# Heads of attention staged on 66 rows, with q and k split on chip and stored in two lumps

## The diff under test

- The negated maximum goes to qz rows 64 and 65 against ones in kz rows 64 and 65; both score matmuls read 66 rows (before: 96 for the maxima, 128 for the scores). Rows 66 to 127 are neither cleared nor read. Since `max_scores` now reads rows 64 and 65 too, they are zeroed before each use of a slot, so once more in slot 0 ahead of group 3.
- `part_hi` and `part_lo` hold all 1024 tokens, in the space of `probs`, in place of two alternating tiles; ScalarE and VectorE no longer wait for stores. Each half of 512 tokens is stored by two DMAs.
- The clearings of slots 0 and 1 are issued first, that of slot 2 after the rotations have ended.

```diff
--- before.py
+++ after.py
@@ -65,6 +65,8 @@
 OUT_START = 12
 NEG_LAG = 2
 STAGE_DMAS = 5
+HEAD_ROWS = 4 * DK
+B_ROWS = HEAD_ROWS + 2
 SLOTS = 3
 
 
@@ -223,6 +225,9 @@
         probs_flat = probs[:, :, :, :].rearrange("p b h n -> p (b h n)")
         att_flat = att[:, :, :].rearrange("p t d -> p (t d)")
 
+        part_hi = probs[:, 0, :, :].bitcast(F32R)
+        part_lo = probs[:, 1, :, :].bitcast(F32R)
+
         attT = probs_flat[:, U * W_ROW:U * W_ROW + N]
 
         attT_first = rows[:, :, :].rearrange("p t r -> p (t r)")[:, 0:N]
@@ -254,8 +259,6 @@
         rope_c = front_sb("rope_c", [P, 2, 2 * D])
         rope_s = front_sb("rope_s", [P, 2, 2 * D])
         qk_rot = front_sb("qk_rot", [P, 2, 2 * D])
-        part_hi = front_sb("part_hi", [P, 2, 4 * P], F32R)
-        part_lo = front_sb("part_lo", [P, 2, 4 * P], F32R)
         front.close()
         qz.append(sb("qz2", [P, 2, HG, HALF], F32R))
         kz.append(sb("kz2", [P, 2, HG, HALF], F32R))
@@ -381,13 +384,18 @@
                     sp.dma_start(w_in_sb[:, :, 0:2 * D], w_in_rows[:, :, 0:2 * D]).then_inc(s_wqk, 16)
             sp.dma_start(w_in_sb[:, :, 2 * D:WIN], w_in_rows[:, :, 2 * D:WIN]).then_inc(s_w, 16)
             sp.dma_start(w_out_sb[:, :, :], w_out.rearrange("(c p) n -> p c n", p=P)).then_inc(s_w, 16)
-            def clear_rows(b):
-
-                sp.wait_ge(s_zero, 2)
-                for tile, lo, hi, src in ((qz, 64, P, zero), (kz, 64, 96, zero), (kz, 96, 98, ones), (kz, 98, P, zero)):
-                    sp.dma_start(tile[b][lo:hi].bitcast(F32).rearrange("p c h (a n) -> p (c h a) n", n=P),
-                                 src[lo:hi, 0:P].rearrange("p (a n) -> p a n", a=1)
-                                 .to_broadcast([hi - lo, HG * NT, P])).then_inc(s_clear[b], 16)
+            def clear_max_rows(b):
+
+                sp.dma_start(qz[b][HEAD_ROWS:B_ROWS].bitcast(F32).rearrange("p c h (a n) -> p (c h a) n", n=2 * P),
+                             zero[HEAD_ROWS:B_ROWS, 0:2 * P].rearrange("p (a n) -> p a n", a=1)
+                             .to_broadcast([2, HG * CT, 2 * P])).then_inc(s_clear[b], 16)
+
+            def set_spare_rows(b):
+
+                sp.dma_start(kz[b][HEAD_ROWS:B_ROWS].bitcast(F32).rearrange("p c h (a n) -> p (c h a) n", n=P),
+                             ones[HEAD_ROWS:B_ROWS, :].rearrange("p (a n) -> p a n", a=1)
+                             .to_broadcast([2, HG * NT, P])).then_inc(s_clear[b], 16)
+                clear_max_rows(b)
 
             def zero_scratch():
 
@@ -397,12 +405,12 @@
                                      zero[:, :]).then_inc(s_zeroed, 16)
                 sp.dma_start(slots[PAIRS:PAIRS + P, :], zero[:, 0:ROW]).then_inc(s_zeroed, 16)
 
-            def store_parts(t):
+            def store_parts(c):
+                n = slice(c * HALF, (c + 1) * HALF)
                 for w, (tile, ready) in enumerate(((part_hi, s_hi), (part_lo, s_lo))):
-                    sp.wait_ge(ready, t + 1)
-                    sp.dma_start(qk_parts[:, w, :].rearrange("(b p) n -> p b n", p=P)[:, :, t * P:(t + 1) * P],
-                                 tile[:, t % 2, :].bitcast(F32).rearrange("p (b n) -> p b n", n=P),
-                                 ).then_inc(s_parts[t % 2], 16)
+                    sp.wait_ge(ready, (c + 1) * CT)
+                    sp.dma_start(qk_parts[:, w, n].rearrange("(b p) n -> p b n", p=P),
+                                 tile[:, :, n].bitcast(F32)).then_inc(s_parts[c], 16)
 
             def stage_k(g, c):
 
@@ -426,28 +434,26 @@
 
             def place_negmax(g, c):
                 sp.wait_ge(s_neg, neg_order.index((g, c)) + 1)
-                sp.wait_ge(s_clear[g % SLOTS], 16 * 4)
-                for r, src in ((96, neg_hi), (97, neg_lo)):
+                sp.wait_ge(s_clear[g % SLOTS], 16 * (2 + g // SLOTS))
+                for r, src in ((HEAD_ROWS, neg_hi), (HEAD_ROWS + 1, neg_lo)):
                     sp.dma_start(qz[g % SLOTS][r:r + 1, c, :, :].bitcast(F32).rearrange("o h (i q) -> o (h i) q", q=P),
                                  src[:, g % 2, c, :].bitcast(F32)).then_inc(s_negd[g % SLOTS][c], 16)
 
-            sp.wait_ge(s_w, 32)
-            clear_rows(0)
-            for t in range(NT):
-                store_parts(t)
-                if t == CT:
-                    for b in range(2):
-                        sp.wait_ge(s_parts[b], 16 * CT)
-                    stage(0, 0)
-            for b in range(2):
-                sp.wait_ge(s_parts[b], 16 * NT)
+            sp.wait_ge(s_zero, 2)
+            set_spare_rows(0)
+            set_spare_rows(1)
+            store_parts(0)
+            sp.wait_ge(s_parts[0], 32)
+            stage(0, 0)
+            store_parts(1)
+            sp.wait_ge(s_parts[1], 32)
             stage(0, 1)
             stage(1, 1)
             stage(1, 0)
-            clear_rows(1)
             place_negmax(0, 0)
             sp.wait_ge(s_vlog, NT)
-            clear_rows(2)
+            sp.wait_ge(s_rot, NT)
+            set_spare_rows(2)
             stage(2, 1)
             stage(2, 0)
             place_negmax(0, 1)
@@ -455,6 +461,7 @@
             for g, c in neg_order[2:]:
                 if (g, c) == (2, 1):
                     sp.wait_ge(s_bp, b_no(0, 0, HG - 1) + 1)
+                    clear_max_rows(0)
                     stage(3, 1)
                     stage(3, 0)
                 place_negmax(g, c)
@@ -636,9 +643,8 @@
 
             def hi_out(t):
                 act.wait_ge(s_qkT, t + 1)
-                if t >= 2:
-                    act.wait_ge(s_parts[t % 2], 32 * (t // 2))
-                act.activation(part_hi[:, t % 2, :], ps[:, 6 + t % 2, :], ACT.Copy).then_inc(s_hi, 1)
+                act.activation(part_hi[:, :, t * P:(t + 1) * P], ps[:, 6 + t % 2, :].rearrange("p (b n) -> p b n", n=P),
+                               ACT.Copy).then_inc(s_hi, 1)
 
             xT_out(0)
             for t in range(NT):
@@ -805,9 +811,9 @@
 
                     for c in range(1 if g == 0 and i < CT else 2):
                         pe.wait_ge(s_staged[g % SLOTS][c], 16 * STAGE_DMAS * (g // SLOTS + 1))
-                    pe.wait_ge(s_clear[g % SLOTS], 16 * 4)
+                    pe.wait_ge(s_clear[g % SLOTS], 16 * (2 + g // SLOTS))
                 bank = a_free(("max", g, i, j, u))
-                pe.matmul(bank[:, 0:width], head_rows(qz, g, j, i, 96), kz[g % SLOTS][0:96, lo // HALF, j, 0:width],
+                pe.matmul(bank[:, 0:width], head_rows(qz, g, j, i, B_ROWS), kz[g % SLOTS][0:B_ROWS, lo // HALF, j, 0:width],
                           start=True, stop=True).then_inc(s_ap, 1)
 
             def neg_transpose(g, c):
@@ -826,7 +832,7 @@
                         pe.wait_ge(s_be, n - len(B_BANKS) + 1)
                     a, b = lo % HALF, (hi - 1) % HALF + 1
                     bank = ps[:, B_BANKS[n % len(B_BANKS)], :]
-                    last = pe.matmul(bank[:, a:b], head_rows(kz, g, j, kt, P), qz[g % SLOTS][:, lo // HALF, j, a:b],
+                    last = pe.matmul(bank[:, a:b], head_rows(kz, g, j, kt, B_ROWS), qz[g % SLOTS][0:B_ROWS, lo // HALF, j, a:b],
                                      start=True, stop=True, skip_group_check=True)
                     if lo == kt * P:
                         last = pe.matmul(bank[:, a:a + P], ident_b[:, :], mask_kq[:, :], start=False, stop=True,
@@ -1009,10 +1015,9 @@
 
             def lo_out(t):
                 dve.wait_ge(s_hi, t + 1)
-                if t >= 2:
-                    dve.wait_ge(s_parts[t % 2], 32 * (t // 2))
-                dve.tensor_tensor(part_lo[:, t % 2, :], ps[:, 6 + t % 2, :], part_hi[:, t % 2, :].bitcast(F32),
-                                  ALU.subtract).then_inc(s_lo, 1)
+                n = slice(t * P, (t + 1) * P)
+                dve.tensor_tensor(part_lo[:, :, n], ps[:, 6 + t % 2, :].rearrange("p (b n) -> p b n", n=P),
+                                  part_hi[:, :, n].bitcast(F32), ALU.subtract).then_inc(s_lo, 1)
 
             for t in range(NT):
                 measure(t)
```

## The program it belongs to

```python
# x: (1, 1024, 256) f32; 16 heads of 16; 64 experts of width 96, top 8
xn = layernorm(x)                                    # both branches read xn
q, k, v = (xn @ w.T for w in (wq, wk, wv))           # per head, then rope on q and k
scores = q @ k.T / sqrt(16); causal mask; softmax    # f32
att = concat(softmax(scores) @ v) @ wo.T
logits = xn @ gate.T; top 8 of softmax(logits), weights normalised
moe = sum over the 8 experts of weight * down(silu(gate(xn)) * up(xn))   # tokens sorted by expert
out = x + att + moe
```

## The kernel as it stood

| what | value |
|---|---|
| time, median of 3 runs | 546.28 us |
| the profiled execution: its time, its span | 552.5 us, 550.7 us |
| busy: PE, DVE, ACT, POOL | 386.8, 273.8, 170.2, 221.5 us |
| scatters to `slots` (POOL, L594) | 64, 964 ns each; POOL idle 68.6 us before the first |
| VectorE busy from 60 to 90 us | 25.95 of 30 us |
| TensorE busy from 120 to 210 us | 24.7 of 90 us, granted clock 0.50 to 0.58 |
| TensorE busy from 210 to 310 us | 94.8 of 100 us, granted clock 0.96 and 1.00 |
| `qz<-zero`, one clearing of 64 rows | 1024 KB |
| `kz<-zero`, one slot's two clearings | 512 and 480 KB |

### Profiler output for the unedited kernel

One profiled execution on the slowest core, in us unless ns is written; L12 is line 12 of the kernel. 1 busy time (PEld: TensorE's weight loads), 2 busy tenths in 40 slices (PEclk: granted clock), 3 DMA queues, 4 the chain that ended last, 5 costly groups with the idle time before them and its releaser, 6 DMA issues.

```text
span 550.7 us, 9478 instructions
## 1 busy us (share of the span) xinstructions
PE 386.8 (70%) x2234; PEld 258.1 (47%) x2234; DVE 273.8 (50%) x1082; ACT 170.2 (31%) x413; POOL 221.5 (40%) x189
## 2 busy tenths in 40 slices
PE   4777776582121049999999998798889888788820
PEld 1345343341100024554553636676667776676710
DVE  5454789240010026788680404456566656655515
ACT  1121100240000024465466672233333333333310
POOL 3540000077777700000000000677777877777740
PEclk9977955576555557999999999899999999999965
DMA  6877999933333300700000037999999999999998
GB/s 185 169 210 208 208 181 186 360 149 131 131 132 132 131 0 2 154 2 2 1 2 1 2 96 242 219 269 273 280 283 288 314 302 271 296 288 290 282 259 266
DMA packets 91051, 99.12 MB, mean 180 GB/s; under 512 B 8979, under 2 KB 83091, under 8 KB 91027
## 3 DMA queue, kind: packets, MB, share of 16 engines
q1 hardware_dynamic: 64851, 67.75, 44.3%
q0 software_dynamic: 16032, 22.29, 19.5%
q10 hardware_dynamic: 10144, 8.79, 5.0%
HBM read 58.92 MB, written 33.46 MB: 168 GB/s over the span
## 4 chain that ended last, share of the span: by engine, by line
PE 28%; DMA 16%; issue 15%; another core or an unknown queue 10%; SPq 9%; DVE 9%; POOL 7%; ACT 4%; POOLq 0%; ACTq 0%; DVEq 0%
DMA y_acc<-att_raw,dst 8%; PE ps L829 8%; POOL y_acc L605 7%; PE ps L851 6%; PE ps L810 5%; SPq L388 4%; DMA qk_parts<-part_lo 3%; SPq L412 2%; DMA probs<-y_acc 2%; DMA qz<-neg_lo 2%; PE ps L942 2%; DVE ps L1133 2%; ACT probs L662 2%; PE ps L832 1%
## 5 line engine op out<-in xcount | busy, mean ns | idle before, releaser
L605 POOL DMA_INDIRECT y_acc<-att_raw,dst x90 | 139.7, 1553 | 201.9 <-ACT att_raw L708 169.4
L662 ACT ACTIVATE probs<-ps 128x128 f32<-128x128 f32 (+3 forms) x192 | 85.5, 491 | 178.5 <-PE ps L832 101.2
L829 PE MATMUL ps<-qz,kz 128*128 128x128 f32 (+3 forms) x192 | 77.2, 453 | 55.1 <-ACT probs L662 36.1
L942 PE MATMUL ps<-att,probs 128*96 128x128 f32 x720 | 95.8, 276 | 4.1 <-issue 2.8
L810 PE MATMUL ps<-kz,qz 96*128 96x512 f32 (+3 forms) x192 | 75.8, 466 | 30.8 <-DVE mx_low L1136 13.4
L594 POOL DMA_INDIRECT slots<-rows,slot_i x64 | 61.7, 964 | 87.8 <-DVE rows L1071 68.6
L942 PEld LDWEIGHTS ps<-att,probs 128*96 128x96 f32 x720 | 89.2, 165 | 14.5 <-issue 7.0
L1133 DVE CUSTOM_DVE_ANT_0 ps<-ps,mask_qk 128x512 f32<-128x512 f32 (+3 forms) x128 | 61.3, 504 | 63.5 <-PE ps L810 38.7
L829 PEld LDWEIGHTS ps<-qz,kz 128*128 128x128 f32 x192 | 40.6, 215 | 90.5 <-ACT probs L662 53.0
L949 PE MATMUL ps<-probs,hidden_sb 96*128 96x256 f32 x180 | 60.7, 419 | 30.0 <-DVE hidden_sb L1223 23.2
L708 ACT ACTIVATE att_raw<-ps,w_slot 128x256 f32<-128x256 f32 x90 | 42.6, 474 | 83.6 <-DVE dst L1209 30.0
(11 more groups left out here) (138 smaller groups left out, 299.4 us busy)
## 6 DMA issues: line engine op xcount, KB each, us to landing
probs<-w_gu SPq DMA_DIRECT2D x96, 192.0 KB
v_aug<-slots SPq DMA_DIRECT2D x96, 160.0 KB
probs<-w_down ACTq DMA_DIRECT2D x88, 96.0 KB
y_acc<-zero SPq DMA_DIRECT2D x12, 384.0 KB
qz<-qk_parts SPq DMA_DIRECT2D x16, 256.0 KB, 7.3
qz<-zero SPq DMA_DIRECT2D x3, 1024.0 KB
probs<-y_acc SPq DMA_DIRECT2D x3, 1024.0 KB, 8.7
qk_parts<-part_hi SPq DMA_DIRECT2D x8, 256.0 KB, 3.7
```

The costliest lines, as they stand in the source:

```text
L605: pool.indirect_dma_start(y_acc[u][:, :], bass.IndirectOffsetOnAxis(ap=dst[u][:, 0:1], axis=0), y_sb[u], None, compute_op=ALU.add).then_in ...
L662: act.activation(probs[:, step % 2, j, lo:hi], ps[:, B_BANKS[n % len(B_BANKS)], lo % HALF:(hi - 1) % HALF + 1], ACT.Exp, scale=DK ** -0.5) ...
L829: last = pe.matmul(bank[:, a:b], head_rows(kz, g, j, kt, P), qz[g % SLOTS][:, lo // HALF, j, a:b], start=True, stop=True, skip_group_check ...
L942: last = pe.matmul(ps[0:I, 2 + b, w * P:(w + 1) * P], wgu[u][:, (2 * c + w) * I:(2 * c + w + 1) * I], xgT[b][:, c * P:(c + 1) * P], start= ...
```

## Measured

New time over old: 1.0387, so slower.

The changed kernel is slower. Its twelve runs lie between 563.28 and 594.41 us (the median on record, over ten of them, is 578.93), against a median of 548.81 us (546.2 to 553.55) for the kernel before on the same chips. The ratio on record is 1.0387, 95% interval 1.0321 to 1.0454. It compares only the fast runs of both kernels, which for the changed one are its four fastest, while the medians stand 1.055 apart. The granted clock is TensorE's clock as the profile shows it, as a share of 2.4 GHz, so 0.50 is 1.2 GHz. The spread is part of the finding: the shorter runs have the higher mean granted TensorE clock (563.28 us at 0.785, 583.00 us at 0.756, 594.41 us at 0.731), where the kernel before, profiled, had 0.839. The forecast was 532 us, from 523 to 542, so it was wrong in sign.

What follows compares the result with a forecast made beforehand. It took a chain through SyncE's late queue to the start of the scatters as the bound. Sum: 546.3 - 13 (queue) - 1.5 (front), about 532 us, range 523 to 542.

Steps and rivals of the forecast that it cites:

- matmuls over 66 rows: Score and maxima matmuls on TensorE: 66 rows instead of 96 or 128 have the same columns, so given nothing.
- a shift of the first scores: From first scores through scatters to the experts' tiles: an earlier start should pass through to the end nearly whole.
- the shorter queue: SyncE's queue: some 6 MB of clearings removed, placing some 3 us behind 86.6 us, scores at about 90 us; 13 us.
- the front: Second half's staging at about 48 to 49 us, its first maximum 1 or 2 us earlier; 1.5 us in the sum.
- way to a slower kernel: Scatters starve TensorE and ScalarE longer, lumps delay second half's staging by 6 us or more: about 558 us; slower by over 2%, 0.07.

## Afterwards

### Why the prediction was wrong: the matmuls' rows set the clock, and the rest of the change came as a gain

**The main cause.** The change let both score matmuls read 66 rows in place of 96 (for the maxima) and 128 (for the scores). That keeps TensorE at 1.2 GHz in long stretches in which it hardly rests, and behind the 64 scatters TensorE is what the kernel waits for. The cleanest test is two kernels with equal DMAs, one reading 96 and 128 rows and the other 66: they took 613.98 and 647.98 us. With the rows alone changed in the kernel before, the time rose from 549.97 to 592.39 us, and the mean granted clock was 0.749, against 0.838 to 0.853 in the kernel before. With 96 and 128 rows again in the changed kernel (spare rows filled by DMAs over 64 partitions, those of two slots later in the queue), the time was 536.92 us, 0.9757 (0.9681 to 0.9834) of the kernel before.

The stretch from the start of the last scatter to the first addition of an expert's tile shows where the time goes. In every kernel it holds the same work (855 to 862 matmuls in the traces), and its length goes with the rows and the clock, whatever else was changed:

| rows read for maxima, scores | kernel | stretch, us | granted clock in it |
|---|---|---|---|
| 96, 128 | before | 156.0 | 0.93 |
| 96, 128 | changed, rows zeroed over 62 partitions | 155.3 | 0.93 |
| 96, 128 | changed, rows filled over 64 partitions | 155.2 | 0.93 |
| 96, 96 | the same, one size changed | 160.6 | 0.90 |
| 66, 128 | changed, rows zeroed over 62 partitions | 160.6 | 0.89 |
| 66, 66 | changed | 179.7 | 0.76 |
| 66, 66 | changed, rows zeroed over 62 partitions | 187.3 | 0.72 |
| 66, 66 | before, with the rows alone changed | 200.4 | 0.66 |

Why fewer rows lower the clock is left open: the runs show that they do, not by what mechanism. The Trainium skill, "TensorE: Matmul & The Clock Gate", Part 1 (The HAM clock gate), says that the default state is throttled and activity releases the throttle, the activity being how busy the engine has been. No run here contradicts that activity counts, but busy time alone does not describe it: between 250 and 282 us the kernel before got 1.00 while busy 30.23 of 32 us, and the changed one 0.50 while busy 32.00 of 32 us.

**The forecast gave nothing for matmuls over 66 rows, since they have the same columns: this step failed.** It is true of one matmul at a given clock (477 ns over 128 rows and 479 ns over 66, for 512 columns at full clock). It is false of the clock: at 1.2 GHz the same matmul took 750 ns, and the rows alone cost 42 us in the kernel before. The forecast took a size out of the array and asked only what one instruction costs.

**The forecast let a shift of the first scores pass through to the end nearly whole: right only with the clock held.** With 96 and 128 rows in the changed kernel the stretch from the last scatter to the first addition was 155.2 us against 156.0 us before, and the gain arrived. In the changed kernel that stretch took 179.7 us, which turned 10.7 us of gain into 13 us of loss at the first addition.

**The forecast had the scores start at about 90 us, 13 us earlier for the shorter queue, and 1.5 us for the front: right in kind, mis-sized.** The first scores moved from 103.50 to 93.08 us, 10.4 us in all. The maxima's placing was issued at 82.78 us and had landed within some 2 us (1.8 us is the median of that DMA), close behind the maxima as forecast, and the counts had been taken at 83.8 us. What the forecast missed is that TensorE's program puts the next group's maxima ahead of these scores, and VectorE's pace held them until 93 us. Before the change TensorE stood idle for the placing only 5.77 us, since the same maxima covered the rest of the wait; so the queue's lateness was worth 5.8 us, not 13. The front gave more than forecast: the first maximum of the second half moved from 60.67 to 55.61 us, 5.1 us. The likely reason is that the conversions no longer waited for stores and the lumps landed in time (median 6.3 us for 1 MB), but the first clearing was also moved, and no run separates the two. The two gains sum to 10.9 us, near what was seen.

**The forecast's way to a slower kernel was starvation beside the scatters and late lumps, for some 558 us (a figure given without its working): neither happened.** The 64 scatters took 79.9 us from first to last, against 80.0 us before, and the second half's staging was issued at 45.94 us, not later than before (49.45 us). The way to a slower kernel that did occur was not on the list.

**Where it sums up.** With 96 and 128 rows, the change gave 549 - 537 = 12 us, near the forecast's 14.5. That is partly luck: the queue's term was over twice too large and the front's over three times too small, and this kernel still clears 64 rows per slot, so the gain did not need fewer clearings, only clearings off the path. The rows alone cost 42 us in the kernel before. Together they would give about 549 - 12 + 42 = 579 us, like the changed kernel's median of 578.93 us; that it fits so closely is chance, since the same sum in the ratios on record, 0.9757 x 1.0731 = 1.047, stands against 1.0387 (1.0321 to 1.0454). The spread of the changed kernel's runs is not resolved further: at 66 rows the clock switches back and forth, and its mean differs from run to run (0.785 to 0.729); what fixes that was not tried.

### To carry to other kernels

Before fewer rows of the contraction are read to save clearings or storage, look at whether TensorE bounds a stretch and which clock it is granted there: here 30 more rows in the matmuls for the maxima and 62 more in those for the scores, all without effect on the result, were worth 34 to 42 us, and the cheap way to have both was to keep the rows and fill them off the path. When a trace shows an engine busy all the time and slower than before, compare the granted clock and the number of instructions per stretch before the busy shares, since busy time hides a halved clock. And when a late transfer is to be mended, read what else stands ahead of the waiting instruction in its engine's own program: only the idle time charged to the transfer (5.77 us here, of the 13 that the forecast counted) is to be had.

### What the runs showed of the hardware

- In this program the granted clock depends on how many rows the score matmuls read. On otherwise equal kernels, with maxima and scores over 96 and 128 rows the stretch from last scatter to first addition took 155.2 us, over 96 and 96 rows 160.6 us; with 66 and 66 rows it took 179.7 to 200.4 us in three kernels. At 66 rows TensorE was at 1.2 GHz for 60 us on end while busy 58.94 us of them.
- Rows of zeros serve: in the two kernels in which the full rows were put back into the changed kernel, rows 66 to 127 held zeros in both operands, or zeros against ones, and the clock was 1.00 from 300 to 360 us in the one and from 210 to 310 us in the other. What other values would do was not tried.
- A DMA from SBUF to SBUF over 62 partitions moved about 50 GB/s, with a DMA share of 0.13, that is 2 of 16 engines; 992 KB held the queue for some 20 us. The fillings over 64 partitions, 1024 KB each, moved some 200 GB/s (203 GB/s between 10 and 18 us in their kernel). The Trainium skill, "DMA: Bandwidth & Descriptors", on why a DMA increments its semaphore by 16, says that the number of engines is the largest up to 16 that divides the outermost size of both sides; for 62 that is 2, and the measured share agrees.
